# Weight bounds on ScalarE, wider stores, and a reordered setup in a one-layer vision kernel

### What does this kernel compute?

```python
A = exp(A_abslog + 1j * A_phase); dtA = log(A)
Cc = (x[..., 0] + 1j * x[..., 1]) * (A - 1) / dtA
h = 2 * real(einsum('chn,hnl->chl', Cc, exp(dtA[:, :, None] * arange(1024))))
# attention: 32 query heads of 32, one shared key and value head, ALiBi, causal, S = 64
h = h + attention(layernorm(h), Wqkv, Wo)          # Wqkv 1024 x 1088, Wo 1024 x 1024
# feed-forward: z = x A_w.T (512 = 64 experts x rank 8), gated by a top-16 softmax
h = h + 2 * ((z * gate) @ B_w.T)
```

### Which lines change?

- The bounds of Wqkv, A_w, B_w and Wo are no longer maxima on VectorE: ScalarE sums absolute values along the rows (Abs with an accumulator). A sum is a larger bound, and the scale becomes 1024 over the bound's power of two in place of 8 over it. Wo's sums are taken block by block during the chunks. A, B and Wo get their scales together, at the end of phase 1.
- ScalarE's high parts of Wqkv are spread over chunks 1 to 8, one block each, three chunks ahead of the low parts; before, eight stood in chunks 2 and 3.
- Stores of `krow` take two issues in place of four, with rows of 512 floats in place of 256; to this end the columns of the small table are permuted. Loads of x for chunks 4 and on are issued by ScalarE's queue.
- Setup: TensorE begins after three loads in place of five; GpSimd forms the exponents; ScalarE takes the poles' sine and cosine ahead of the table sines; tables are finished in the order of use; the scale of Wqkv is made after chunk 0.
- Wo's split into high and low parts moves from the middle of tile 0 to before and early in tile 0.
- In tile 0's step, ScalarE copies keys and values of tile 1, and splits them, around the second half of tile 0's exponentials; VectorE forms their low parts ahead of its last low part of the probabilities.

```diff
-            def spread_max(w, to):
-                pe.wait_ge(wmax, w + 1)
+            def spread_bound(w, to):
+                if w in (RW, OW):
+                    pe.wait_ge(wmax, 1 if w == RW else 2)
+                else:
+                    pe.wait_ge(wsum, w)
...
-            k_v = h_dram.rearrange("(c h) (qh ql r) -> ql c h qh r", h=SEQ, ql=2, r=RW_)
+            k_v = h_dram.rearrange("(c h) (l w) -> l c h w", h=SEQ, l=2)
...
-                for ql in range(2):
-                    for qh in range(2):
-                        sp.dma_start(k_v[ql, :, bass.ds(n * HC, HC), qh, :],
-                                     src[ql * BATCH:(ql + 1) * BATCH, :, qh, :]).then_inc(k_stored[b], 16)
+                for l in range(2):
+                    sp.dma_start(k_v[l, :, bass.ds(n * HC, HC), :],
+                                 src[l * BATCH:(l + 1) * BATCH, :, :]).then_inc(k_stored[b], 16)
...
@@ ScalarE @@
+            act.activation(consts[:, 7:8], quarter[:, 0:1], ACT.Sin)
...
+            act.activation(g4[:, 8, :], turn[:, :, one], ACT.Sin, scale=TURN).then_inc(pole_sin, 1)
+            sines(0, im, A_COLS, -1)
+            sines(0, im, Q_COLS, 1)
+            act.wait_ge(turn_ready, 2)
+            act.activation(g4[:, 7, :], turn_abs[:, :, one], ACT.Sin, bias=quarter[:, 0:1],
+                           scale=-TURN).then_inc(pole_sin, 1)
+            cosines(0, re, slice(0, NA + NQ), 1)
...
+            def weight_sum(view, junk, to):
+                act.activation(junk, view, ACT.Abs, accum_out=to).then_inc(wsum, 1)
...
+            weight_sum(stage[:, :], wqkv_s[:, 0, :, :].rearrange("p k n -> p (k n)"), scales[:, QW, 0:1])
+            act.wait_ge(a_in, 16)
+            weight_sum(stage_a, junk[:, 0:ZT * HID], scales[:, AW, 0:1])
+            act.wait_ge(b_in, 16)
+            weight_sum(stage_b, junk[:, ZT * HID:2 * ZT * HID], scales[:, BW, 0:1])
...
-            for b in range(2):
-                chunk(2 + b, 1, b)
...
-                for k in range(b * KT // 2, (b + 1) * KT // 2):
+            for n in range(CHUNKS):
+                chunk(n, n % 2)
+                if n + 4 < CHUNKS:
+                    next_x(act, n + 2, n % 2)
...
+                k = n - 1
+                if 0 <= k < KT:
                     act.activation(wqkv_s[:, 0, k, :], stage[:, k * QKV:(k + 1) * QKV], cp,
                                    scale=scales[:, QW, 4:5]).then_inc(wqkv_hi, 1)
...
+                k = n - 7
+                if 0 <= k < KT:
+                    act.wait_ge(wo_in[(k + 2) % 4], 16 * (k // 4 + 1))
+                    weight_sum(stage[:, k * HID:(k + 1) * HID], junk[:, 0:HID], wo_sums[:, k:k + 1])
...
@@ ScalarE, step @@
                 if on("attn"):
+                    if not early:
+                        keys_values(i)
                     if isinstance(i, int) and i == 0:
-                        high_rows(i, on)
-                        act.wait_ge(wscale, OW + 1)
-                        split_wo(0)
-                        split_wo(1)
-                    hi("q_1", i, halves(qT, 4, 4), q_hi)
                         split_wo(2)
                         split_wo(3)
+                    if not early:
+                        split_keys(i, odd)
+                    if isinstance(i, int) and i == 0:
+                        high_rows(i, on)
+                    hi("q_1", i, halves(qT, 4, 4), q_hi)
...
+                if first:
+                    keys_values(1)
                 if on("attn"):
                     exps(1)
+                    if first:
+                        split_keys(1, 1)
                     high_probs(1)
@@ GpSimd @@
+            pool.tensor_tensor(etab, aT.unsqueeze(2).broadcast_to([P, SEQ, TK]),
+                               times[:, 0, :].unsqueeze(1).broadcast_to([P, SEQ, TK]),
+                               ALU.mult).then_inc(exponent_ready, 1)
             pool.wait_ge(exp_done, 1)
-            pool.wait_ge(sin_done, 8)
-            pool.tensor_tensor(re, vtab[0][:, :, one], etab[:, :, one], ALU.mult).then_inc(pole_read, 1)
+            pool.wait_ge(pole_sin, 2)
+            pool.tensor_tensor(re, gre, etab[:, :, one], ALU.mult).then_inc(pole_read, 1)
@@ VectorE @@
-            dve.tensor_tensor(etab, aT.unsqueeze(2).broadcast_to([P, SEQ, TK]),
-                              times[:, 0, :].unsqueeze(1).broadcast_to([P, SEQ, TK]),
-                              ALU.mult).then_inc(exponent_ready, 1)
...
-            dve.wait_ge(wqkv_in, 16)
-            weight_max(QW, stage[:, :])
-
-            dve.wait_ge(pole_read, 2)
...
-            weight_scale(RW, ps[:, 2, 0:P])
-            weight_scale(QW, ps[:, 3, 0:P])
...
-            for b in range(2):
-                chunk(b, b)
+            chunk(0, 0)
+            weight_scale(RW, QW, ps[:, 2, 0:2 * P])
+            chunk(1, 1)
+            chunk(2, 0)
...
-            dve.wait_ge(a_in, 16)
-            weight_max(AW, stage_a)
-            dve.wait_ge(b_in, 16)
-            weight_max(BW, stage_b)
-            weight_scale(AW, bank["sc3"][:, 0:P])
-            weight_scale(BW, bank["sc2"][:, 0:P])
+            dve.wait_ge(wsum, OW - 1 + KT)
+            dve.tensor_reduce(scales[:, OW, 0:1], wo_sums[:, :], AX, ALU.max).then_inc(wmax, 1)
+            weight_scale(AW, OW, bank["sc3"][:, 0:3 * P])
...
@@ VectorE, step @@
+                if early:
+                    low_values(i, odd)
+                    lo("q_1", i, qT, 4, 4, q_hi, 2 * i + 2)
+                    normalise(0, h_in, xn1, i + 1, xn1_ready)
...
                     if isinstance(i, int) and i == 0:
+                        split_wo(2)
                         normalise(0, h_in, xn1, i + 1, xn1_ready)
+                        split_wo(3)
...
-                if isinstance(i, int) and i == 0:
-                    for m in range(WO_PARTS):
-                        split_wo(m)
+                    split_wo(0)
+                    split_wo(1)
...
+                if first:
+                    low_keys(1)
                 if on("attn"):
                     low_probs(1)
...
-                if isinstance(i, int) and i == -1:
-                    dve.wait_ge(wo_in, 16 * KT)
-                    weight_max(OW, stage[:, 0:KT * HID])
-                    weight_scale(OW, bank["sc3"][:, 0:P])
```

More of the change, by code:

```diff
@@ L56 @@
 TAKEN = -3.0e38
+SCALED_TO = 1024.0
 FIRST, LAST = -1, TILES + 1
@@ L152, in vit_layer @@
         consts = sb("consts", [P, 8])
+        wo_sums = sb("wo_sums", [P, KT])
         keys_s = sb("keys_s", [P, RDIM])
@@ L238, in vit_layer @@
         k_stored = [sem(f"k_stored{n}") for n in range(2)]
-        wqkv_in, wo_in, a_in, b_in = sem("wqkv_in"), sem("wo_in"), sem("a_in"), sem("b_in")
+        wqkv_in, a_in, b_in = sem("wqkv_in"), sem("a_in"), sem("b_in")
+        wo_in = [sem(f"wo_in{n}") for n in range(4)]
         poles_T = sem("poles_T")
@@ L259, in vit_layer @@
         wmax = sem("wmax")
+        wsum = sem("wsum")
         wmax_spread = sem("wmax_spread")
@@ L322, in phase1_over, with load_x, next_x @@
             for b in range(2):
-                eng.wait_ge(k_stored[b], 64 * CHUNKS // 2)
+                eng.wait_ge(k_stored[b], 32 * CHUNKS // 2)
         def apart(eng):
             eng.sem_inc(passed)
+        x_v = x.rearrange("c h n t -> c (h n t)")
+        def load_x(eng, n, buf):
+            w = HC * 2 * MODES
+            eng.dma_start(xin[buf], x_v[:, bass.ds(n * w, w)]).then_inc(x_in[buf], 16)
+        def next_x(eng, n, b):
+            wait(eng, xT_ready, n + 1)
+            load_x(eng, n + 2, b)
         block = ctx.enter_context(nc.Block())
@@ L335, in _ @@
             for dst, src in ((ident[:, :], ident_c), (al_s, abslog), (ph_s, phase)):
-                sp.dma_start(dst, src).then_inc(const_in, 16)
+                sp.dma_start(dst, src).then_inc(poles_in, 16)
             sp.dma_start(times, times_c).then_inc(tab_in, 16)
[L338 to L347, removed]
+            sp.dma_start(keys_s[0:NE, :], keys).then_inc(keys_in, 16)
+            sp.dma_start(wq_s, wq).then_inc(keys_in, 16)
+            load_x(sp, 0, 0)
+            load_x(sp, 1, 1)
             sp.dma_start(stage[:, :].rearrange("p (k n) -> p k n", k=KT),
@@ L353, in _ @@
                          bw.rearrange("(m p) k -> p m k", p=P)).then_inc(b_in, 16)
-            def next_x(n, b):
-                wait(sp, xT_ready, n + 1)
-                load_x(n + 2, b)
-            k_v = h_dram.rearrange("(c h) (qh ql r) -> ql c h qh r", h=SEQ, ql=2, r=RW_)
+            k_v = h_dram.rearrange("(c h) (l w) -> l c h w", h=SEQ, l=2)
             def store_k(n, b):
                 wait(sp, krow_ready, HC * (n + 1))
-                src = krow[b].rearrange("p (h q r) -> p h q r", h=HC, q=2)
-                for ql in range(2):
-                    for qh in range(2):
-                        sp.dma_start(k_v[ql, :, bass.ds(n * HC, HC), qh, :],
-                                     src[ql * BATCH:(ql + 1) * BATCH, :, qh, :]).then_inc(k_stored[b], 16)
-            next_x(0, 0)
```

(162 more changed lines are left out.)

40 lines of the change are left out of this document (22 added, 18 removed).

### What did one profiled run look like?

The page is one execution under the profiler, slowest core; times in us unless marked ns, Lnnn a source line. Parts: engine busy times, 40 slices in busy tenths (PEclk is TensorE's granted clock), DMA queues, the critical chain, the costliest instruction groups (busy, mean ns, idle before and its releaser), DMA issues.

```text
span 1380.7 us, 40016 instructions
## 1 busy us (share of the span) xinstructions
PE 1283.2 (93%) x15572; PEld 866.3 (63%) x15572; DVE 1027.9 (74%) x1738; ACT 717.7 (52%) x2795; POOL 214.4 (16%) x436
## 2 busy tenths in 40 slices
PE   2578686999999999999999999999999999999998
PEld 2456464666666666666666666666666666666643
DVE  7888886777777777777777777777777777777653
ACT  3253466555555555555555555555555555555430
POOL 1588200111111111111111001110011111111000
PEclk9999898999999999999999999999999999999999
DMA  7279723354655555655555454555555545556432
GB/s 272 65 196 262 187 52 77 79 107 108 117 116 116 116 116 116 116 115 116 116 116 113 111 101 109 107 110 104 108 105 107 105 107 109 114 115 116 101 85 61
DMA packets 339130, 161.24 MB, mean 117 GB/s; under 512 B 303504, under 2 KB 322064, under 8 KB 338976
## 3 DMA queue, kind: packets, MB, share of 16 engines
q1 hardware_dynamic: 338976, 158.84, 52.8%
HBM read 49.75 MB, written 33.55 MB: 60 GB/s over the span
## 4 chain that ended last, share of the span: by engine, by line
PE 81%; DVE 7%; ACT 4%; SPq 3%; DMA 3%; issue 1%; POOL 1%; DVEq 0%; ACTq 0%; POOLq 0%
PE ps L547 49%; PE ps L565 23%; PE ps L600 3%; PE ps L583 3%; SPq L367 2%; ACT arena L830 2%; PE ps L496 1%; DVE scales L975 1%; DMA h_rows<-arena 1%; DMA arena<-arena 1%; DVE wo_s L1112 1%; ACT wqkv_s L724 1%; POOL arena L878 0%; SPq L380 0%; DVE wb_s L1079 0%
## 5 line engine op out<-in xcount | busy, mean ns | idle before, releaser
L830 ACT ACTIVATE arena<-arena 128x64 f32<-128x64 f32 x1024 | 339.9, 333 | 41.3 <-DVE arena L1226 41.3
L565 PE MATMUL ps<-arena,wqkv_s 128*128 128x128 f16 x6144 | 356.0, 220 | 0.0
L565 PEld LDWEIGHTS ps<-arena,wqkv_s 128*128 128x128 f16 x6144 | 350.5, 99 | 0.5
L547 PE MATMUL ps<-wo_s,arena 128*128 128x512 f16 x1536 | 336.7, 379 | 3.0 <-DVE arena L1091 2.9
L547 PEld LDWEIGHTS ps<-wo_s,arena 128*128 128x128 f16 x1536 | 149.5, 98 | 185.9 <-issue 6.0
L896 POOL TENSOR_SCALAR arena<-arena 128x1 f32<-128x1 f32 x64 | 37.4, 584 | 1031.2 <-DVE arena L1179 829.3
L830 ACT ACTIVATION_READ_ACCUMULATOR arena<-arena 128x1 f32 x1024 | 191.7, 187 | 0.0
L750 ACT ACTIVATE arena<-ps 128x512 f16<-128x512 f32 x128 | 76.4, 597 | 205.8 <-PE ps L565 188.3
L547 PE MATMUL ps<-wa_s,arena 128*128 128x512 f16 x768 | 176.2, 379 | 0.0
L547 PE MATMUL ps<-wb_s,arena 128*128 128x512 f16 x768 | 171.0, 379 | 2.3 <-DMA arena<-arena 2.3
L1091 DVE TENSOR_TENSOR arena<-ps,arena 128x512 f16<-128x512 f32 x128 | 85.3, 686 | 103.9 <-ACT arena L750 103.7
(11 more groups left out here) (152 smaller groups left out, 1415.1 us busy)
## 6 DMA issues: line engine op xcount, KB each, us to landing
arena<-h_rows SPq DMA_DIRECT2D x64, 512.0 KB, 4.3
h_rows<-arena SPq DMA_DIRECT2D x64, 256.0 KB, 4.3
out_rows<-arena SPq DMA_DIRECT2D x32, 512.0 KB, 3.2
stage<-in_L_attn_Wqkv SPq DMA_DIRECT2D x1, 4352.0 KB, 13.8
stage<-in_L_attn_Wo SPq DMA_DIRECT2D x8, 512.0 KB, 5.8
arena<-in_x SPq DMA_DIRECT2D x16, 128.0 KB, 4.9
wb_s<-in_L_ffn_A_w SPq DMA_DIRECT2D x1, 2048.0 KB, 18.3
wo_s<-in_L_ffn_B_w SPq DMA_DIRECT2D x1, 2048.0 KB, 23.6
```

The costliest lines, as they stand in the source:

```text
L547: mm = pe.matmul(dst, xt[:, s, k, :], w[:, ws, k, cols], start=(k == 0 and n == 0), stop=(k == ktiles - 1 and n == 2))
L565: mm = pe.matmul(bank[BANK_OF[user]][:, (m % 4) * P:(m % 4 + 1) * P], wqkv_s[:, ws, k, m * P:(m + 1) * P], x1T[:, s, k, :], start=(k == 0 ...
L830: ins = act.activation(v, v, ACT.Exp, bias=nmax[:, h:h + 1], accum_out=ssum[:, h:h + 1])
```

### How long did it take before?

| | before |
|---|---|
| median of 3 runs | 1383.58 us (1381.05 to 1388.33) |
| profiled execution, its own time | 1382.56 us |
| its span | 1380.7 us |
| TensorE busy | 1283.2 us (93%) |
| VectorE busy | 1027.9 us (74%) |
| ScalarE busy | 717.7 us (52%) |
| GpSimd busy | 214.4 us (16%) |
| mean granted TensorE clock | 0.986 of full speed |

### What did the forecast say?

TensorE was taken to bound the kernel after about 260 us, unchanged, and chains of short waits over all engines before that. Gains of 11 + 5 + 4 + 2 + 8 = 30 us gave 1353 us, range 1338 to 1368.

### What happened to the run time?

Change in run time: -2.4%.

The changed kernel took 1351.13 us (median of 4 runs, 1350.07 to 1352.21) against 1384.99 us before (median of 4, 1381.05 to 1388.33): a ratio of 0.9759, with a 95% interval of 0.974 to 0.9778. The profiled execution took 1350.07 us, with a span of 1348.3 us.

The account below looks back on a forecast made before the run.

Parts of the forecast that it names:

- Setup: Before the first chunk: Wqkv's bound and the exponents' product leave VectorE; first chunk 12 us earlier, 11 us remaining after ScalarE's sums.
- ScalarE's sums: In the setup: 16,896 columns, an estimated 16 us ahead of ScalarE's first evacuation, ending near 42 us with little given back.
- The step that failed: In the setup: the exponents' product, 2304 columns and an estimated 2.6 us, leaves VectorE.
- Chunks: The sixteen chunks: only those before and behind the middle stretch can gain from fewer sync-queue stores and loads; 5 us.
- the middle stretch: In the chunks: VectorE is busy 29.82 of 30 us, so moving stores and loads off the sync queue cannot speed it up.
- Wo's maximum: Between the phases: the 8.60 us bound of Wo holds up tile 0's queries; some 4 us of it is exposed.
- Wo's split: Between the phases: halves of 3.79 and 9.04 us stand on the chain, but tile 0's exponentials run beneath them; 2 us.
- Tile 1's keys taken early: Before ScalarE's second half of tile 0's exponentials: tile 1's 7.99 us of queries then run beneath them; 8 us.
- The strongest case against: In every chunk: ScalarE's sums and waits for Wo's blocks stall some 3 us, undoing the setup; 1395 us; slower given 0.03.

### Why was the prediction right in sum, and where its terms were off?

The prediction was 1353 us, a gain of 30 us in the work ahead of the stretch that TensorE bounds, with that stretch unchanged. Measured were 1351.1 us. The main cause of the outcome is the one named: chains of short waits in the first 260 us became shorter, and TensorE's first unbroken block of matmuls starts at 230.4 us in place of 263.3, while from there to the end the traces show 1117.4 us before and 1117.9 us after. The two parts that weigh most when put back alone are the spreading of Wqkv's high parts on ScalarE (9.0 us) and the bound of Wqkv taken off VectorE (6.6 us). The setup, the chunks and the stretch from there to the block gave 9.8, 8.4 and 14.7 us against forecasts of 11, 5 and 14. Inside them the terms erred in both directions, and that their sum came so near is in part luck.

- **Setup, forecast 11 us; the first chunk came 9.8 us earlier.** That the maximum over Wqkv on VectorE (9.16 us) held up the tables was right: with it alone put back, the first chunk came 6.6 us later, and so did TensorE's first block. That ScalarE's sums, forecast at 16 us, would end near 42 us and give little back was right too: they ended at 42.7 us, and ScalarE then waited 0.58 us for TensorE. Two parts had no price in the forecast and were not put back: TensorE began after three loads, so that VectorE's first copy came at 4.53 us in place of 6.61, and ScalarE's load of the sine table (1.28 us), which came at 20.49 us right ahead of the sines, now comes at 12.95 us, before their operands are ready.
- **The step that failed: that the product for the exponents, once off VectorE, saves 2.6 us.** While GpSimd forms it, for 4.07 us, VectorE's 64-column operation beside it lasts 3.94 us in place of 0.20. With the product back on VectorE (2.56 us), the first chunk and TensorE's first block came 1.1 us earlier, so this part of the change costs about 1 us. The times are too coarse to show it (0.9763 and 0.9759 of the kernel before); the traces do. The Trainium skill has the rule for it, in "SBUF — State Buffer", section "Who interferes with whom": VectorE and GpSimd share a pair of memory ports, and a `tensor_scalar` in a two-port mode waits for all of a GpSimd instruction that was issued first. The trace agrees: the 3.94 us end with GpSimd's instruction.
- **Chunks, forecast 5 us; the traces give 8.4.** That the middle stretch keeps its pace was right: VectorE is full there and most steps are 5.85 us in both kernels. The term was mis-sized at both ends, since the forecast named only the stores and loads as what could gain. Ahead of the middle stretch, ScalarE made Wqkv's high parts in two bunches of four in the kernel before, and the two steps behind them held 4.8 us above the pace; with the bunches alone put back into the new kernel, TensorE's first block came 9.0 us later, more than with any other part. Behind the middle stretch the last four steps fell from 25.9 to 21.8 us; with the four stores a chunk and all loads of x put back on the sync queue they took 25.4 us, and TensorE's first block came 2.2 us later. Together that is more than the 8.4 us, so what the parts cost when put back is not what each was worth in the kernel before.
- **Wo's maximum, forecast 4 us.** From tile 0's first statistics to its queries went 19.0 us before and 16.7 after: 2.3 us by the trace. Before, TensorE waited 2.9 us for this maximum ahead of the queries; after, that wait is gone, but the 14 matmuls of 512 columns ahead of them took 6.06 us in place of 4.95, at a granted clock of 0.50 (1.2 GHz) in place of 0.63; TensorE had stood still for 4.2 and 4.5 us ahead of them. The maximum was not put back alone.
- **Wo's split, forecast 2 us, because the exponentials would hide it.** Put back into the middle of tile 0 alone it cost 5.4 us. Sixteen exponentials take 5.3 us, at 0.33 us each, as the short records of the accumulator lie beneath the next one. VectorE's four low parts take 9.1 us: its first scaling of the probabilities came 10.0 us behind the first exponential in place of 5.7. So this step failed too: the exponentials do not hide VectorE's half of the split.
- **Tile 1's keys taken early, forecast 8 us, the whole of its queries' second half.** With tile 1's keys and values taken in its own step again, tile 1's exponentials began 3.7 us later and TensorE's first block 5.3 us, 1.6 us of which came with a lower granted clock in the queries just ahead of it. The queries did leave the chain, but a transpose of tile 0's probabilities, 4.43 us, took part of their place.

The parts put back one at a time come to 27.4 us of the 32.9 by which TensorE's first block moved (6.6, 9.0, 2.2, 5.4 and 5.3, less 1.1). The rest, 5.5 us, holds Wo's maximum, TensorE's earlier start and the order of the sines, none of them tried, whatever the parts do to each other, and the clock, which moves a single trace's block by some 1.5 us.

The strongest case against, 1395 us because sums and waits for Wo's blocks would stall each chunk by 3 us on ScalarE and undo the setup, did not come: in the second half of the chunks ScalarE waited 2.3 us for stores, and no wait for Wo's blocks is on record. Its price does not follow from its terms either: sixteen stalls of 3 us on the forecast of 1353 us give 1401 us even with the setup's gain kept.

### What carries over to other kernels?

When one engine bounds the steady state, set marks in both traces up to the start of that state: a gain ahead of it then reaches the end, and each can be tested by putting one part back. Give more than one mark, as the clock can move the last one. Ahead of moving an operation to GpSimd to free VectorE, look at what VectorE runs beside it: here a 2.56 us saving became a loss of 1.1 us. Work of an engine that also evacuates is best cut into short pieces, spread over the steps: here eight copies of 1.2 us, one a step, left the steps from chunk 4 to 9 at 5.85 us, where two bunches of four cost 9.0 us.

### What was unexpected of the hardware?

The blocked VectorE operation appears in the profile as busy, 3.94 us for 64 columns, and not as a wait; only its neighbours of the same shape, at 0.20 us, give it away. The same shows behind chunk 0, where the clamp of two scales takes 2.14 us beside GpSimd's sum, against 0.15 us for such an operation on one scale before. TensorE's first contraction waits for these scales and starts at 41.20 us, about 1 us after GpSimd's sum, its last factor, is ready (40.24 us). GpSimd pays too: its second sum of a chunk lasts 3.4 us in chunks 4 to 11, where it starts 0.2 us behind VectorE's low part of Wqkv (1.40 us), and 2.4 us in the chunks behind them. So its 29.5 busy us of 30 in the middle are not all work. VectorE's products with one operand in PSUM ran beside GpSimd's sums at 1.2 us all the while.
